# Last feed-forward: all experts for all tokens, or only the chosen pairs in tiles of 128

### Which function is being tuned?

```python
def _L3_ffn_ref(hidden_states, gate_w, gate_up_proj, down_proj):   # E = 8, I = 512, H = 128
    ...
    probs = jax.nn.softmax(x @ gate_w.T, axis=-1)
    w, idx = jax.lax.top_k(probs, TOP_K)                            # TOP_K = 2
    w = w / jnp.sum(w, axis=-1, keepdims=True)
    combine = jnp.zeros((T, E), x.dtype).at[jnp.arange(T)[:, None], idx].add(w)
    def step(acc, inputs):
        gup, dn, ce = inputs
        g, u = jnp.split(x @ gup.T, 2, axis=-1)
        acc = acc + ce[:, None] * (jax.nn.silu(g) * u @ dn.T)
        return (acc, None)
    out, _ = jax.lax.scan(step, jnp.zeros_like(x), (gate_up_proj, down_proj, combine.T))
    return out.reshape(B, S, H)
x = x + _L3_ffn_ref(_layernorm(x, axis=-1), L3_ffn_gate_w, L3_ffn_gate_up_proj, L3_ffn_down_proj)
```

### What does the change do?

A pair is a token with one of its two experts. The tokens are cut into two halves of 1024; each half has 2048 pairs, and each expert's pairs in a half get a segment of whole tiles of 128 slots, 23 tiles a half (the most that can be needed), 46 in all. The routing phase turns the normed x to rows of tokens, ranks the pairs by matmuls and small VectorE operations, and computes each pair's slot and each tile's expert. GpSimd scatters the rows into an array in memory by indirect DMAs, 128 rows each, 16 for a half; this array was filled with zeros during the layer norm. The main phase reads tiles back, turns each, multiplies it with the weights of its expert (the expert's number is a register, so the weights' address is only known when the program runs), turns the hidden values, multiplies down, and stores the rows. GpSimd gathers each token's two rows by indirect DMAs once all tiles of its half are stored; VectorE weighs and adds them, TensorE turns them back, VectorE adds them to x. The helper `layernorm` gets an option to clear one tile ahead of its late loads. Empty slots are computed as well.

```diff
+GROUPS = 2
...
                     pool.memset(tile, value).then_inc(filled, 1)
+                if cleared_late is not None:
+                    pool.memset(cleared_late, 0.0).then_inc(late_cleared, 1)
 
             @block.sync
             def _(sp):
                 for tile, dram in loads:
                     sp.dma_start(tile, dram).then_inc(landed, 16)
+                if cleared_late is not None:
+                    sp.wait_ge(late_cleared, 1)
...
+    TG = NT // GROUPS
+    TILES = (2 * TG * P + E * (P - 1)) // P
+    ALL = GROUPS * TILES
...
+        tokens_in, results = sb("tokens_in", [P, ALL, P]), sb("results", [P, ALL, P])
+        xs_dram = [nc.dram_tensor(f"l3f_xs{g}", (TILES * P, D), F32).ap() for g in range(GROUPS)]
+        ys_dram = [nc.dram_tensor(f"l3f_ys{g}", (TILES * P, D), F32).ap() for g in range(GROUPS)]
+        rows = k.s1.rearrange("p (t d) -> p t d", d=D)
+        loads = [*((xs.rearrange("(j p) d -> p j d", p=P), zeros[:, :].unsqueeze(1).to_broadcast([P, TILES, D])) for xs in xs_dram),
+                 (weight[:, :, 0:2 * FT, :].rearrange("p e j f -> p e (j f)"), A["L3_ffn_gate_upT"].rearrange("e p f -> p e f")),
+                 *((weight[:, e, 2 * FT:, :], A["L3_ffn_downT"][e].rearrange("(j p) d -> p j d", p=P)) for e in range(E))]
         (weights_landed,) = ctx.enter_context(phase(nc, "weights_landed", []))
...
-                  late=weights, late_landed=weights_landed)
...
+                  late=loads, late_landed=weights_landed, cleared_late=zeros[:, :])
...
+                    pe.wait_ge(chosen_done, 1)
+                    pe.matmul(k.bank(1, P), chosen[:, :, :].rearrange("p e t -> p (e t)"), k.mean_mat[:, :], start=True, stop=True)\
+                        .then_inc(totals_done, 1)
+                    pe.wait_ge(matrix, 7)
+                    pe.matmul(k.bank(3, P), earlier[:, :], chosen[:, :, :].rearrange("p e t -> p (e t)"), start=True, stop=False)
+                    pe.wait_ge(totals_copied, 1)
+                    pe.matmul(k.bank(2, E * GROUPS), totals[:, :], in_block[:, :, :].rearrange("p e g -> p (e g)"), start=True, stop=True)\
+                        .then_inc(counted, 1)
+                    pe.matmul(k.bank(3, P), totals[:, :], same[:, :], start=False, stop=True).then_inc(ranked, 1)
+
...
+                    dve.wait_ge(counted, 1)
+                    dve.tensor_scalar(tiles[:, :, :].rearrange("p e g -> p (e g)"), k.bank(2, E * GROUPS),
+                                      1.0 / P, 0.5 - 1.0 / (2 * P), ALU.mult, ALU.add).then_inc(step, 1)
+                    dve.wait_ge(step, 7)
+                    dve.tensor_scalar(tiles[:, :, :], tiles[:, :, :], ROUND, -ROUND, ALU.add, ALU.add).then_inc(step, 1)
+                    dve.wait_ge(step, 8)
+                    for g in range(GROUPS):
+                        dve.tensor_tensor(lower[:, g, :, :], below[:, :, :], tiles[:, :, g].unsqueeze(1).to_broadcast([P, E, E]),
+                                          ALU.mult).then_inc(step, 1)
+                    dve.wait_ge(step, 8 + GROUPS)
+                    dve.tensor_reduce(base[:, :, :], lower[:, :, :, :], AX.X, ALU.add).then_inc(step, 1)
+                    dve.wait_ge(step, 9 + GROUPS)
+                    dve.wait_ge(ranked, 1)
+                    for g in range(GROUPS):
+                        dve.scalar_tensor_tensor(slot_of[:, :, TG * g:TG * (g + 1)],
+                                                 base[:, g, :].unsqueeze(2).to_broadcast([P, E, TG]), float(P),
+                                                 k.bank(3, P).rearrange("p (e t) -> p e t", t=NT)[:, :, TG * g:TG * (g + 1)],
+                                                 ALU.mult, ALU.add).then_inc(step, 1)
+                    dve.wait_ge(step, 9 + 2 * GROUPS)
                     for b in range(2):
+                        dve.tensor_tensor(pick[:, b, :, :], pick[:, b, :, :], slot_of[:, :, :], ALU.mult).then_inc(step, 1)
+                    dve.wait_ge(step, 11 + 2 * GROUPS)
...
+                    dve.tensor_copy(slot[:, :, :], slot_f[:, :, :]).then_inc(slots_ready, 1)
...
+                    dve.tensor_reduce(expert_f[:, :], passed[:, :, :], AX.X, ALU.add).then_inc(step, 1)
+                    dve.wait_ge(step, 14 + 4 * GROUPS)
+                    dve.tensor_scalar(expert[:, :], expert_f[:, :], float(E - 1), None, ALU.min).then_inc(experts_ready, 1)
...
+                    for c in range(NC):
+                        act.wait_ge(turned, c + 1)
+                        act.copy(rows[:, 4 * c:4 * (c + 1), :].rearrange("p t d -> p (t d)"), k.bank(4 + c)).then_inc(rows_copied, 1)
...
+                    sp.wait_ge(weights_landed, 16 * len(loads))
...
-        units = [(c, e, f) for c in range(NC) for e in range(E) for f in range(FT)]
...
+        PARTS = [list(range(TILES * g, TILES * (g + 1)))[i:i + 4] for g in range(GROUPS) for i in range(0, TILES, 4)]
+        first_read = {tiles_[0]: n for n, tiles_ in enumerate(PARTS)}
+        gathered_rows = [k.s2.rearrange("p (t d) -> p t d", d=D), k.s3.rearrange("p (t d) -> p t d", d=D)]
+        mixed = k.s4.rearrange("p (t d) -> p t d", d=D)
...
+                @block_.gpsimd
+                def _(pool):
+                    for g in range(GROUPS):
+                        for t in range(TG * g, TG * (g + 1)):
+                            for b in range(2):
+                                pool.indirect_dma_start(xs_dram[g], bass.IndirectOffsetOnAxis(slot[:, b, t:t + 1], 0),
+                                                        rows[:, t, :], None).then_inc(sent[g], 16)
+                    for t in range(NT):
+                        if t % TG == 0:
+                            pool.wait_ge(stored[t // TG], 16 * TILES)
+                        for b in range(2):
+                            pool.indirect_dma_start(gathered_rows[b][:, t, :], None, ys_dram[t // TG],
+                                                    bass.IndirectOffsetOnAxis(slot[:, b, t:t + 1], 0)).then_inc(gathered[t // 4], 16)
...
+                    for n, tiles_ in enumerate(PARTS):
+                        g = tiles_[0] // TILES
+                        if tiles_[0] % TILES == 0:
+                            sp.wait_ge(sent[g], 16 * 2 * TG)
+                        sp.dma_start(tokens_in[:, tiles_[0]:tiles_[-1] + 1, :],
+                                     xs_dram[g][P * (tiles_[0] - TILES * g):P * (tiles_[-1] + 1 - TILES * g), :].rearrange("(j p) d -> p j d", p=P))\
+                            .then_inc(read[n], 16)
...
+                @block_.tensor
+                def _(pe):
+                    experts = [pe.value_load(expert[0:1, j:j + 1], min_val=0, max_val=E - 1) for j in range(ALL)]
+
+                    def turn(j):
+                        if j in first_read:
+                            pe.wait_ge(read[first_read[j]], 16)
+                        if j >= 2:
+                            pe.wait_ge(x_copied, j - 1)
+                        pe.transpose(k.bank(6 + j % 2, P), tokens_in[:, j, :], k.mat("ident")).then_inc(turned, 1)
+
+                    def hidden_turn(j):
+                        pe.wait_ge(gated, j + 1)
+                        if j >= 1:
+                            pe.wait_ge(h_copied, j)
+                        for f in range(FT):
+                            mm = pe.transpose(k.bank(4)[:, P * f:P * (f + 1)], h[:, j % 2, P * f:P * (f + 1)], k.mat("ident"))
+                        mm.then_inc(h_turned, 1)
+
+                    def down(j):
+                        pe.wait_ge(h_copied, j + 1)
+                        if j >= 1:
+                            pe.wait_ge(out_copied, j)
+                        for f in range(FT):
+                            mm = pe.matmul(k.bank(5, P), ht[:, j % 2, f, :], weight[:, experts[j], 2 * FT + f, :],
+                                           start=(f == 0), stop=(f == FT - 1))
+                        mm.then_inc(out_done, 1)
+
+                    turn(0)
+                    for j in range(ALL + 2):
+                        if j + 1 < ALL:
+                            turn(j + 1)
+                        if j < ALL:
+                            pe.wait_ge(x_copied, j + 1)
+                            if j >= 2:
+                                pe.wait_ge(acted, j - 1)
+                            pe.matmul(k.bank(j % 2), xt[:, j % 2, :], weight[:, experts[j], 0:FT, :].rearrange("p f d -> p (f d)"),
+                                      start=True, stop=True).then_inc(gate_done, 1)
+                            if j >= 2:
+                                pe.wait_ge(gated, j - 1)
+                            pe.matmul(k.bank(2 + j % 2), xt[:, j % 2, :], weight[:, experts[j], FT:2 * FT, :].rearrange("p f d -> p (f d)"),
+                                      start=True, stop=True).then_inc(value_done, 1)
+                        if 0 <= j - 1 < ALL:
+                            hidden_turn(j - 1)
+                        if j >= 2:
+                            down(j - 2)
```

(198 more changed lines are left out.)

31 lines of the change are left out of this document (11 added, 20 removed).

### What does the profiler show before the change?

The page is one execution under the profiler, slowest core; times in us unless marked ns, Lnnn a source line. Parts: engine busy times, 40 slices in busy tenths (PEclk is TensorE's granted clock), DMA queues, the critical chain, the costliest instruction groups (busy, mean ns, idle before and its releaser), DMA issues. The chain is left out here.

```text
span 3222.7 us, 43686 instructions
## 1 busy us (share of the span) xinstructions
PE 2866.9 (89%) x15302; PEld 1309.3 (41%) x15334; DVE 2043.4 (63%) x3714; ACT 1741.2 (54%) x3498; POOL 369.1 (11%) x311
## 2 busy tenths in 40 slices
PE   6489999999998889888755999999999999969999
PEld 3223232323223544543223455554545455434444
DVE  4499999999927857854542757657676676732222
ACT  4326666666666755754312757557665665722222
POOL 0330000000003413410001110101101010003000
PEclk8779999999999999998976999999999999979999
DMA  0232020000002001000022110101001010042000
GB/s 22 83 46 31 4 27 1 1 1 1 1 1 74 2 27 53 2 8 10 30 88 51 40 25 16 40 1 40 20 21 40 1 40 1 1 132 52 1 1 13
DMA packets 70893, 84.69 MB, mean 26 GB/s; under 512 B 13674, under 2 KB 56084, under 8 KB 70164
## 3 DMA queue, kind: packets, MB, share of 16 engines
q1 hardware_dynamic: 65364, 74.56, 10.2%
q10 hardware_dynamic: 5312, 7.34, 0.7%
HBM read 52.23 MB, written 4.26 MB: 18 GB/s over the span
## 5 line engine op out<-in xcount | busy, mean ns | idle before, releaser
L960 DVE TENSOR_REDUCE tops<-psum 128x1 f32<-128x512 f32 x960 | 606.7, 684 | 61.6 <-PE psum L890 58.2
L936 ACT ACTIVATE probs_t<-psum 128x1024 f32<-128x1024 f32 x512 | 498.0, 1021 | 269.4 <-PE psum L917 269.2
L1897 ACT ACTIVATE probs<-psum,neg_max,unscale_l3a 128x512 f32<-128x512 f32 (+3 forms) x640 | 452.2, 713 | 114.1 <-DVE neg_max L1943 112.4
L1934 DVE TENSOR_REDUCE tops<-psum 128x1 f32<-128x512 f32 (+2 forms) x576 | 351.2, 618 | 164.7 <-PE psum L1788 161.8
L1815 PE MATMUL psum<-mats,probs 128*128 128x128 f32 x2176 | 335.1, 278 | 14.4 <-ACT probs L1897 4.8
L890 PE MATMUL psum<-ks_l1a,qs_l1a 96*128 96x512 bf16 x960 | 334.8, 388 | 3.7 <-DVE tops L960 3.7
L1815 PEld LDWEIGHTS psum<-mats,probs 128*128 128x128 f32 x2176 | 253.4, 141 | 178.3 <-issue 61.2
L1763 PE MATMUL psum<-probs_t,scratch 128*64 128x512 f32 (+3 forms) x1280 | 313.3, 555 | 4.9 <-ACT probs_t L1911 3.9
L917 PE MATMUL psum<-qs_l1a,ks_l1a 99*128 99x512 bf16 x1024 | 305.2, 380 | 0.9 <-ACT probs_t L936 0.4
L906 PE MATMUL psum<-probs_t,scratch 128*32 128x512 f32 x2048 | 272.7, 605 | 0.6 <-ACT probs_t L936 0.6
L1784 PE MATMUL psum<-scratch,q_parts 128*128 128x512 f16 (+3 forms) x640 | 225.3, 352 | 52.2 <-ACT probs L1897 35.7
(11 more groups left out here) (349 smaller groups left out, 4261.6 us busy)
## 6 DMA issues: line engine op xcount, KB each, us to landing
xpos<-in_const_xpos SPq DMA_DIRECT2D x8, 1024.0 KB
q_parts<-halves SPq DMA_DIRECT2D x128, 64.0 KB, 2.0
scratch<-halves SPq DMA_DIRECT2D x128, 64.0 KB, 2.0
k_low<-halves SPq DMA_DIRECT2D x128, 64.0 KB, 2.0
xe_l3f<-combine_dram SPq DMA_DIRECT2D x4, 2048.0 KB
w_l2f<-in_L_ffn_w ACTq DMA_DIRECT2D x2, 2048.0 KB, 11.2
up_l3f<-in_L_ffn_gate_upT SPq DMA_DIRECT2D x1, 4096.0 KB
qs_l1a<-pieces_dram SPq DMA_DIRECT2D x27, 128.0 KB
```

The costliest lines, as they stand in the source:

```text
L936: act.activation(probs_t[:, n % 4, :], k.psum[:, 2 * CH * (n % 2):2 * CH * (n % 2) + 2 * CH], ACT.Exp, scale=8.0 ** -0.5).then_inc(exped, 1)
L960: dve.tensor_reduce(tops[:, b % 2, m // NC, m % NC:m % NC + 1], ring_bank(e), AX.X, ALU.max)\
L1897: act.activation(probs[:, b % 2, n % 4, CH * j:CH * j + w], k.bank(c % S_BANKS, w), ACT.Exp, scale=unscale[:, h:h + 1], bias=neg_max[:, n ...
L1934: dve.tensor_reduce(tops[:, n % 2, j:j + 1], bank, AX.X, ALU.max).then_inc(part_max, 1)
```

### How long did it take before?

| what | value |
|---|---|
| time, median of 3 | 3221.02 us |
| profiled execution: its own time | 3224.48 us |
| its span in the profile | 3222.7 us |
| PE (matmul) busy | 2866.9 us, 89% |
| DVE busy | 2043.4 us, 63% |
| ACT busy | 1741.2 us, 54% |
| POOL busy | 369.1 us, 11% |
| mean granted TensorE clock | 0.95 |

### What happened to the run time?

Change in run time: -3.6%.

The changed kernel takes 3104.22 us (median of 4 runs, 3102.60 to 3107.11) against 3221.4 us: ratio 0.9638, 95% interval 0.9621 to 0.9654, so 117 us faster. The profiled execution took 3104.45 us, its span is 3102.7 us.

A forecast was written before the change was run, and what follows sets the result against it. TensorE was taken to bound the last feed-forward. From 3221 us, 138 us less for the tiles, 15 us more for the head and 31 us more for the tail gave 3129, rounded to 3130 us; range 3085 to 3185 us.

The forecast's parts named there:

- TensorE bounds the stage: Last feed-forward: TensorE's products set its length, 331 us before and 193 us after, 138 us less.
- The strongest way to a slower kernel: Main phase: tile steps without overlap, about 7 us each, 46 tiles in 322 us, 3260 us in all; slower had chance 0.08.
- 4.2 us a tile: Main phase: TensorE needs 3.2 to 4.2 us a tile; 4.2 taken because of waits, 193 us for 46 tiles.
- the upper end: Down product of a tile: 1.8 us by its eight records, against 0.86 us by its columns.
- The tail, +31 us: After the last tiles: last store 2, 16 gathers 19, landing 2, weighing, turning and adding 4, draining two tiles 4 us.
- the two bounds that the forecast took from plain DMAs: Price of an indirect DMA on GpSimd: between 0.33 us (plain issue) and 2.0 us (whole trip), put at 1.2 us.
- The head, +15 us: Before the first tile: shares' load −14.9, small VectorE operations 6, 16 scatters 19, landing, reading and first turn 5 us.

### Why was the prediction right, and where its terms were off?

The forecast was 3130 us, in a range of 3085 to 3185 us, faster; the time is 3104.22 us. The main cause is the one it named: TensorE bounds the last feed-forward, and computing only the chosen pairs takes its stream from 331.2 us to 149.4 us, 181.8 us less. Two stretches at its ends give back 65 us: 37.1 us ahead of the first tile and 28.1 us behind the last. With 16 empty tiles added, the stream grew by 49.9 us, 3.12 us a tile, and the time by 56 us. So the tiles are all on the path, and leaving products out is what saved the time. That the total came within 26 us of the forecast is in part luck: the forecast had the tiles 44 us too dear and the head 22 us too cheap.

**TensorE bounds the stage: right.** The forecast took TensorE's work for the length of the stage, before and after. The stream after is as dense as before: 148.4 of 149.4 us are matmuls, at a granted clock of 0.98. The strongest way to a slower kernel, tiles whose steps don't overlap (7 us each), did not come: a tile follows the last one after 3.16 us. VectorE is busy for 74 and ScalarE for 40 of the 149 us.

**4.2 us a tile: 44 us too much in all.** The forecast had 46 tiles at 4.2 us, 193 us; the stream took 149.4 us, 3.16 us a tile and 4 us for its start and end. Of the 1.0 us a tile, 0.9 is the cost of the down product. It was put between 0.86 us by its columns and 1.8 us by its eight records, and the upper end was taken, with 0.22 us a record from a projection. Those records had 256 columns. Here a record of 128 columns takes 0.11 us, and the eight 0.89 us: the cost is in the columns, and the weight loads (192 ns each) lie under the products. What the upper end was also to cover, waits in each tile, did not come either. Addresses from registers cost nothing per tile: with expert numbers fixed at build time the tiles were still 3.16 us apart.

**The tail, +31 us: nearly right.** It is +28.1 us. (4 of the 31 us were for draining the last two tiles, which falls into the stream as cut here; without them the forecast is 27.) 16 gathers on GpSimd at 1.25 us each are not hidden, as forecast; this price lies between the two bounds that the forecast took from plain DMAs, 0.33 and 2.0 us.

**The head, +15 us: 22 us too little.** It is +37.1 us. The parts that the forecast named held. A scatter takes 1.26 us where 1.2 was put, the routing is 3.8 us longer where 6 was put, and landing and read of the first tiles take 5.1 us (with one group, where nothing else holds the first turn) where 5 with that turn was put. Two waits were not named:

- The layer norm phase. It ends with a barrier, and SP's part lasts as long as it issues loads. Before, SP issued the 6 MB of weights there as two loads and was done with them in 1.5 us. The change puts two zero fills ahead of them and splits the second load into eight, and SP is busy until 17 us after the normalization is done; the scoring starts 28.2 us after the phase's start and not 10.8. With the eight down loads issued one phase later, and nothing else changed, it started after 11.5 us and the kernel took 3091.68 us; with the fills moved instead, after 17.3 us, and the kernel took 3092.75 us. Both were on the path through one barrier. The forecast has no term for this phase: neither the fills nor the loads, nor the time in which SP issues them, stand in its sum.
- TensorE's own register loads. It reads 46 expert numbers at the start of the main phase, and its first turn comes 30.7 us after that start, 5.3 us after the first tokens have landed (8.2 − 2.9 us). Without the register loads the first turn came 2.9 us after the read's issue, and the kernel took 3099.82 us. The forecast did not price these loads.

So two errors offset each other in part: 44 us too much for the tiles, 22 us too little for the head. With 3 us less in the tail and 3 us in the unchanged part ahead, that makes 28 us between the forecast and the profiles, and 26 us between the forecast and the median times. Either error alone would have put the time inside the range, at 3086 or 3152 us.

**Two halves.** The indirect DMAs are why the tokens are cut in two. With one group and 39 tiles the stream was 22.6 us shorter, but the tail 20.2 us and the head 11.9 us longer, and the kernel took 3115.51 us. The head grew by 16 scatters (20.2 us), less 5.3 us because the register loads then hide behind them, less 1.8 us in the layer norm phase, which has less fill, and 1.1 us in the routing.

Not settled: why eight loads of 256 KB hold SP for 14.5 us (with the fills moved), where in the kernel before one load of the same 2 MB took 0.82 us of SP. The 4 MB load ahead of them was issued in 0.43 us, in both, so the bytes alone don't hold SP. Of the 14.5 us, 10.9 lie in three of the eight loads; through most of that time the DMA engines moved some 400 GB/s, so it may be that SP was held until earlier data had moved; that isn't shown. Whether the number of DMAs in flight or the shape of the pieces decides was not tried, and neither were the down weights as one load in the changed kernel.

### What carries over to other kernels?

When sparse work replaces dense work, price three stretches by themselves: the stream by its columns, and what stands ahead of the first tile and behind the last one, where nothing hides an indirect DMA. In a kernel of phases, look at who reaches each barrier last; an engine that only issues loads can hold all others, and moving its loads one phase on is cheap if the next phase is longer than they are: here it cost 1.9 us under a phase of 19.0 us. A wait for which the profile shows no releaser can be the engine's own sequencer, as it was here, so look there for register loads before blaming the data.

### What did the hardware show that was not expected?

- Reading numbers into registers of TensorE's sequencer is slow: in the four kernels with two halves that read 46 of them, the first turn comes 30.2 to 30.7 us after the phase's start, and with no such reads it comes after 25.3 us, as soon as the tokens have landed. Divided by 46 that is an estimate of 0.66 us each; no run shows a second count of such reads where they end last. They have no row of their own in the profile. The chain of waits of the changed kernel goes through 23 scatters to the first tile, though the first half needs only 16; the true releaser was hidden.
- SP's row for issuing a DMA can be long: 16.7 us for eight loads together, and 5.25 us for a 4 MB load behind the fills that takes 0.43 us without them. The Trainium skill, page "Perfetto Trace Analysis", section "DMA Instruction — HWDGE (DVE, Sync)", says that this row ends when the descriptors have been generated and the sequencer is free, and not when the data has moved. The trace agrees: behind the 16.7 us SP waited another 2.8 us for the last load to land.
- GpSimd issues an indirect DMA of 128 rows of 512 bytes every 1.25 to 1.26 us, while one takes 2.2 us (scatter) or 2.5 us (gather) from issue to landing: they overlap, and a series is priced by its issue. The Trainium skill, page "DMA: Bandwidth & Descriptors", section "Anatomy of one DMA — SWDGE (gpsimd) path", gives about 2.0 us of fixed cost for one DMA; the landing times agree, the price in a series is lower.
